# An eight-core transformer layer: value projection by column group, denominators moved by VectorE, output weights requested block by block

## The edit

Value jobs run group by group: all 16 tiles of group 0, then of group 1, and so on; the DMAs of group 1's weights wait for input tiles 9, 11, 13 and 15. Denominators are moved by two VectorE copies ahead of the reciprocal, and the normalisation is placed one step earlier. `xnf` is laid out by token group, so that each 16 KB block of `wo` covers one token group; block `og` waits only for that group's projections of the last pair. Blocks 0 and 1 are requested in the last pair but one, 2 and 3 in the last. The first four residual tiles are requested in the last pair but one. Output units start at step 5 of the last pair, 8 matmuls to a step, instead of at step 10 with 10 to a step.

```diff
-LAG = 7
-V_JOBS = ([job for i in range(TT + LAG)
-           for job in ([(0, i)] if i < TT else []) + ([(1, i - LAG)] if i >= LAG else [])]
-          + [(og, tt) for og in (2, 3) for tt in range(TT)])
+V_JOBS = [(og, tt) for og in range(4) for tt in range(TT)]
...
-FILL_LAST = [0] * 10 + [10 * i for i in range(0, 11)]
+FILL_LAST = [0] * 5 + [8 * i for i in range(0, 16)]
...
-    xnf = at("xnf", 0, [P, DC, T], BF16)
+    xnf = at("xnf", 0, [P, NQG, DC, 512], BF16)
...
             for c in range(4):
+                if og == 1:
+                    tt = 9 + 2 * c
+                    e.wait_ge(s_ldx[tt % 4], 16 * (tt // 4 + 1))
                 e.dma_start(wv[og % 2][:, 4 * c:4 * c + 4, :],
...
-        e.wait_ge(s_ldx[3], 16)
...
         def normalize(G):
-            e.wait_ge(s_rs, 32 * (G + 1))
+            e.wait_ge(s_oc, 2 * (G + 1))
+            if G:
+                e.wait_ge(s_nm, n)
+            for h in range(2):
+                e.tensor_copy(rs[64 * h:64 * h + 64, :],
+                              oc[64 - 64 * h:128 - 64 * h, G % 2, h, :]).then_inc(s_rs, 1)
+            e.wait_ge(s_rs, 2 * (G + 1))
             e.reciprocal(rs[:, :], rs[:, :]).then_inc(s_nm, 1)
...
-            if ends_query_group(S - 3):
-                normalize(query_group(S - 3))
+            if ends_query_group(S - 2):
+                normalize(query_group(S - 2))
...
+                if qg == 1 and fc + 2 == FC:
+                    load_out_weights(e, 0)
+                if qg == 2 and fc + 2 == FC:
+                    load_out_weights(e, 1)
                 if qg == 0 and fc + 1 == FC:
-                    load_out_weights(e)
+                    load_out_weights(e, 2)
+                    load_out_weights(e, 3)
...
-        def shift(G):
-            e.wait_ge(s_oc, 2 * (G + 1))
-            if G:
-                e.wait_ge(s_nm, 3 * G)
-            e.dma_start(rs[0:64, :], oc[64:128, G % 2, 0, :]).then_inc(s_rs, 16)
-            e.dma_start(rs[64:128, :], oc[0:64, G % 2, 1, :]).then_inc(s_rs, 16)
...
-            if S == (FC - 1) * NS + 3:
-                load_out_bias(e)
+            if S == (FC - 2) * NS + 3:
                 for U in range(4):
                     load_residual(e, U)
+            if S == (FC - 1) * NS + 1:
+                load_out_bias(e)
...
-    def load_out_weights(e):
-        e.wait_ge(s_qk, 8 * FC)
+    def load_out_weights(e, og):
+        e.wait_ge(s_qk, 8 * (FC - 1) + 2 * og + 2)
         e.wait_ge(s_v, len(V_JOBS))
-        for og in range(4):
-            for c in range(4):
-                e.dma_start(wo[:, og, 4 * c:4 * c + 4, :],
-                            dwo[og, :, c * 2048:(c + 1) * 2048]).then_inc(s_ldwo[og], 16)
+        for c in range(4):
+            e.dma_start(wo[:, og, 4 * c:4 * c + 4, :],
+                        dwo[og, :, c * 2048:(c + 1) * 2048]).then_inc(s_ldwo[og], 16)
```

More of the change, by code:

```diff
@@ L303, in val_tensor @@
                     e.wait_ge(s_wv[og % 2][dc // 4], 16 * (og // 2 + 1))
-                ins = e.matmul(pa[n % NVB][:, :], xnf[:, dc, tt * P:(tt + 1) * P], wv[og % 2][:, dc, :],
+                ins = e.matmul(pa[n % NVB][:, :], xnf[:, tt // 4, dc, (tt % 4) * P:(tt % 4 + 1) * P], wv[og % 2][:, dc, :],
                                start=(dc == 0), stop=(dc == DC - 1))
@@ L322, in x_copies @@
                 e.wait_ge(s_tp, 2 * tt + g + 1)
-                e.tensor_copy(xnf[:, g * 8:(g + 1) * 8, tt * P:(tt + 1) * P],
+                e.tensor_copy(xnf[:, tt // 4, g * 8:(g + 1) * 8, (tt % 4) * P:(tt % 4 + 1) * P],
                               ptp[g][:, :].rearrange("p (c f) -> p c f", c=8)).then_inc(s_tpc, 1)
@@ L418, in project @@
                 e.wait_ge(s_rp, 4 * (gg - 2) + 2)
-        ins = e.matmul(pf[gg % 2][:, :], wqk[fc % 2][:, k, dc, :], xnf[:, dc, tg * 512:(tg + 1) * 512],
+        ins = e.matmul(pf[gg % 2][:, :], wqk[fc % 2][:, k, dc, :], xnf[:, tg, dc, :],
                        start=(dc == 0), stop=(dc == DC - 1))
@@ L633, in att_sync @@
             load_table(e, 1, tg)
-        for S in range(NSTEP + 3):
-            if ends_query_group(S - 2):
-                shift(query_group(S - 2))
+        for S in range(NSTEP + 1):
             for gg in (groups_of(S - 1) if S else ()):
@@ L674, in load_residual @@
         tt, og = unit_tile(U)
+        if U == 0:
+            e.wait_ge(s_qk, 8 * (FC - 1))
         if U >= 4:
```

## The computation

```python
def layernorm(x): return (x - mean(x)) / sqrt(var(x) + 1e-5)
# per core: x [2048 tokens, 2048]; 32 heads of 64
qkv = layernorm(x) @ Wqkv + b_qkv
q, k, v = rope(q), rope(k), v                    # rotary on 32 of each 64
p = softmax(causal(q @ (k / 8).T))
x = x + (p @ v) @ Wout + b_out
h = silu(layernorm(x) @ Wg.T) * (layernorm(x) @ Wu.T)   # 8-bit weights
x = x + h @ Wd.T
```

## Where the time went without the edit

| What | Value |
| --- | --- |
| Measured times | 4125.7, 4145.81 (median), 4425.5 us |
| Profiled execution | 4124.3 us, span of slowest core 4122.7 us |
| TensorE busy (PE) | 4042.2 us, 98% |
| VectorE busy (DVE) | 1737.0 us, 42% |
| ScalarE busy (ACT) | 1016.4 us, 25% |
| Value stage | to 276.8 us, when the last value job ends |
| Attention, pairs 3 to 15 | 419 to 1139 us, 13 pairs |
| Last pair and output projection | 1139 to 1440 us |
| 1180 to 1190 us | PE busy 0.00 us, granted clock 0.68 |
| `wo` DMAs | 16 of 512 KB, median 34.2 us from issue to landing |
| Feed-forward stage | from 1440 us to the end |

### One profiled run, no edit

One profiled execution on the slowest core, in us unless ns is written; L12 is line 12 of the kernel. 1 busy time (PEld: TensorE's weight loads), 2 busy tenths in 40 slices (PEclk: granted clock), 3 DMA queues, 4 the chain that ended last, 5 costly groups with the idle time before them and its releaser, 6 DMA issues.

```text
span 4122.7 us, 54083 instructions; the slowest of 8 cores (4109.2 to 4122.7 us)
## 1 busy us (share of the span) xinstructions
PE 4042.2 (98%) x19552; PEld 1796.3 (44%) x19552; DVE 1737.0 (42%) x2474; ACT 1016.4 (25%) x1120; POOL 481.4 (12%) x823
## 2 busy tenths in 40 slices
PE   6999999999979999999999999999999999999999
PEld 3443333333324444444444444444444444444444
DVE  6337777777734444432124443104444212444311
ACT  3007888888840011110001110001111000011000
POOL 0001221211110011111111111111111111111110
PEclk9999999999989999999999999999999999999999
DMA  9213333333286665445675554666545566555565
GB/s 235 42 30 76 78 80 78 74 74 71 67 166 173 163 206 164 148 150 160 186 209 170 153 153 143 180 192 200 157 150 153 155 187 189 154 153 153 153 187 150
DMA packets 274050, 594.00 MB, mean 144 GB/s; under 512 B 15360, under 2 KB 15360, under 8 KB 269312
## 3 DMA queue, kind: packets, MB, share of 16 engines
q0 software_dynamic: 211856, 436.27, 37.3%
q1 hardware_dynamic: 61936, 154.27, 14.2%
HBM read 372.41 MB, written 33.55 MB: 98 GB/s over the span
## 4 chain that ended last, share of the span: by engine, by line
PE 90%; DMA 5%; DVE 2%; issue 1%; ACT 1%; SPq 0%; DVEq 0%; POOL 0%; ACTq 0%; POOLq 0%
PE pa L857 43%; PE pa L872 21%; PE pf L419 11%; PE pa L304 5%; PE sAB L478 4%; DMA xresb<-x 3%; PE oA L499 3%; PE oB L499 3%; DMA rs<-oc 1%; DMA wv<-wv_t 1%; DVE xresb L711 1%; DVE xresb L714 1%; ACT eb L537 0%; DVE rs L561 0%; PE ptp L788 0%
## 5 line engine op out<-in xcount | busy, mean ns | idle before, releaser
L857 PE MATMUL pa<-xn2f_a,wring 128*128 128x512 bf16 x4096 | 887.4, 379 | 4.2 <-DVE xresb L714 4.2
L872 PE MATMUL pa<-wring,h_sb 128*128 128x512 bf16 x4096 | 885.3, 379 | 0.0
L857 PE MATMUL pa<-xn2f_b,wring 128*128 128x512 bf16 x4096 | 885.2, 379 | 0.0
L537 ACT ACTIVATE eb<-sAB,consts 128x1024 bf16<-128x1024 f32 (+3 forms) x640 | 662.2, 1077 | 193.6 <-PE sAB L478 192.0
L969 ACT ACTIVATE sil<-gl,gs_sb 128x512 f32<-128x512 f32 x256 | 183.8, 723 | 2033.6 <-DVE gl L907 2033.4
L857 PEld LDWEIGHTS pa<-xn2f_a,wring 128*128 128x128 bf16 x4096 | 400.7, 98 | 486.8 <-issue 6.5
L872 PEld LDWEIGHTS pa<-wring,h_sb 128*128 128x128 bf16 x4096 | 400.8, 98 | 482.3
L857 PEld LDWEIGHTS pa<-xn2f_b,wring 128*128 128x128 bf16 x4096 | 400.6, 98 | 482.3
L419 PE MATMUL pf<-xnf,wqk 128*128 128x512 bf16 x2048 | 492.9, 380 | 0.0
L914 DVE TENSOR_TENSOR usb<-pa,hsr 128x512 f32<-128x512 f32 x256 | 177.1, 692 | 466.2 <-PE pa L857 466.2
L907 DVE TENSOR_TENSOR gl<-pa,hsr 128x512 f32<-128x512 f32 x256 | 175.9, 691 | 453.9 <-PE pa L857 445.6
(11 more groups left out here) (62 smaller groups left out, 1931.6 us busy)
## 6 DMA issues: line engine op xcount, KB each, us to landing
wring<-wg_t POOLq DMA_DIRECT2D x128, 1024.0 KB, 5.3
wring<-wu_t POOLq DMA_DIRECT2D x128, 1024.0 KB, 5.3
wring<-wd_t POOLq DMA_DIRECT2D x128, 1024.0 KB, 5.3
tab<-rope_t SPq DMA_DIRECT2D x64, 512.0 KB, 3.6
xbuf<-x SPq DMA_DIRECT2D x16, 1024.0 KB, 12.4
wqk<-wqk_t POOLq DMA_DIRECT2D x16, 1024.0 KB, 11.1
rs<-oc SPq DMA_DIRECT2D x128, 128.0 KB, 2.4
xresb<-x SPq DMA_DIRECT2D x64, 256.0 KB, 4.8
```

The lines of the kernel that those rows point to most:

```text
L537: e.activation(eb[:, n % NEB, :, o:512], sAB[n % 2][:, :, o:512], AF.Exp, bias=C_NEG4, scale=C_8TH).then_inc(s_ex, 1)
L857: ins = e.matmul(pa[n % NBANK][:, :], w[:, dc, j * P:(j + 1) * P], xn2f[tg % 2][:, dc, :], start=(dc == 0), stop=(dc == DC - 1))
L872: ins = e.matmul(pa[n % NBANK][:, :], h_sb[:, 8 * q8 + i, ts * P:(ts + 1) * P], w[:, i, :], start=(q8 == 0 and i == 0), stop=(q8 == 7 and ...
```

## Timing with the edit

Run time stayed within half a per cent, down by 0.43%.

The kernel after takes 0.9957 of the time before, with a 95% interval of 0.9939 to 0.9974: 18 us faster, between 11 and 25. Some executions of both kernels ran with whole groups of cores at a lower granted clock; they are left out here, and without them the median is 4107.4 us after (ten runs) against 4122.2 us before (six runs).

The account below looks back on a forecast made before the run. TensorE was taken to bound the kernel almost everywhere; 4124.3 us + 13.6 for the value stage - 31 for the last pair gave 4107 us, put at 4112 because timed runs lie somewhat above the profiled one, range 4090 to 4138.

Parts of the forecast that it names:

- +13.6 for the value stage: Value stage: nine pairs of jobs now split, each costing 1.5 us more, in all about +13.6 us.
- -31 for the last pair: Last pair: 44 us lost before, 13 us left after the denominator DMA chain goes, counted as -31 us.
- +5: Whole kernel: timed runs lie somewhat above the profiled one, so 4112 us instead of 4107.
- 44 us are lost before: Last pair before feed-forward at 1440 us: TensorE loses 44 us in waits and at a lower clock.
- 13 us will be left: Last pair after the change: 13 us still lost to unfilled first steps and residual loads.
- 257 us: TensorE work from 1139 us to feed-forward: attention, 64 units of 3.45 us, about 8 us of transposes and sums.
- chain of denominator DMAs: Last pair: denominator DMAs stand behind output weights, one for 20.25 us; copies, early weights and early units remove this.
- VectorE, forecast to add nothing: Steady attention: copies raise VectorE from 535 to about 608 of 720 us, under TensorE, so nothing is added.
- 0.70 us each: VectorE: two half-width copies per query group at about 0.70 us each, 90 us in all.
- The way to a slower kernel that the forecast named: Attention: longer normalisation holds back rotary work and projections about 1 us in each of 64 query groups, some 4170 us.

## Afterwards

### Why the prediction was right in its direction, and where it missed

**The outcome and its main cause.** The kernel became 0.43% faster (ratio 0.9957, 0.9939 to 0.9974), because TensorE stood still less in the last pair of heads: from its first scores to its last attention matmul that pair took 85.2 to 86.1 us on the eight cores before, and 63.2 to 63.3 us after, with the same matmuls in it. The whole stretch from the first query-key matmul to feed-forward fell from 1155.5 to 1130.7 us on the median core. The largest part is that VectorE moves the denominators. With them on DMAs again, the normalisation one step later and all else as in the kernel after, that stretch was 1155.5 us; with the output units started late as well, so that none of them waits for its operand, it was 1148.5 us, against 1133.1 us with VectorE copies. Before, a 128 KB transfer of denominators needed 2.3 us in quiet traffic, but 10.44 and then 20.25 us beside the 8 MB of output weights. VectorE waited for it ahead of its other work, so a finished output unit was not evicted, and TensorE lost 15.5 us at once. The column-group order of the value projection took 13.7 us of the gain back.

**Which steps failed.** The forecast was a sum: 4124.3 us, +13.6 for the value stage, -31 for the last pair, +5 because timed runs lie above the profiled one, which makes 4112 us. The value-stage term came true. The forecast change of 12 us came out at 18 us by the ratio and 15 by the medians. The -31 was mis-sized: measured -24.8 us on the median core and -26.2 between the slowest cores of the two profiles. The +5 had the wrong sign: the timed runs of the kernel after have their median at 4107.4 us, 4.8 under its profiled execution of 4112.2. That the sum without the +5, 4107 us, is the measured median is luck: the gain was taken 5 us too large, and the timed runs lay 5 us lower than the profile.

**The value stage, forecast at +13.6 us: right.** The forecast counted nine pairs of jobs that are now split, each at the cost of the overlap with a second job, 1.5 us. The value stage grew from 277.4 to 291.1 us, +13.7. With the interleaved order put back in the kernel after, it ended at 277.9 us and the median span fell from 4103.4 to 4092.2 us. Of the 5.86 us of a tile alone TensorE has 3.63 us of value matmuls in the chain; the other 2.2 us are VectorE copies (0.40, 0.24 and 0.69 us) and the steps between them.

**The last pair, forecast at -31 us: right in mechanism, too large in size.** The step was: 44 us are lost before, 13 us will be left. Work after the start of the last pair is 257 us by that forecast. On the slowest core before (core 5) 44.7 us were lost, as read; on the slowest core after (core 7, another one) 18.6 us were left and not 13. On the median core 37 us were lost before (1155.5 - 861.4 - 257) and 12 are left. So the 13 us for unfilled steps and residual loads fits the median core, and the 44 us does not. Of the slowest core's excess over the median before, 8.0 us, 7.4 lie in the output projection after attention (216.0 us against 208.6). TensorE waits there 9.6 us for the eviction of units by VectorE, which itself waits for residual tiles; on the other cores it waits 2.3 to 8.0 us, mostly near 4. After, it is there again: 7.5 us on the slowest core, 1.0 to 3.9 on the others. The change leaves these waits alone.

**One bundle where there were three parts.** The forecast named copies, early weights and early units together as what removes the chain of denominator DMAs. Taken apart, from 1155.5 us: copies alone 9.9 us; early weights and residual tiles alone 7.0 us; both 22.4 us; early units 2.4 us more with the copies, and 7.0 us lost without them. By core spans over many executions, with the value order taken out, the same steps are 13, 9.5 (16 cores only), 22 and 4.4 us, and 6 us lost. So the profiles would have the first two parts worth 5.5 us more together than apart, and the spans nothing; that surplus is not shown. The forecast did not see that early weights move the bulk traffic to the pair before, where denominators by DMA then took 16 and 23 us in the chains of the slowest cores. Without the copies, early loads shortened the last pair by 14.6 us and lengthened the pairs before it by 6.1.

**VectorE, forecast to add nothing: right, with the copies overpriced.** The forecast took 0.70 us each from a multiplication of the same shape; they took 423 ns, 44.0 us instead of 73 over 104 copies. VectorE's 535 of 720 us in steady attention became 583, not 608 as forecast, and TensorE stayed at 716.5 of 720. The way to a slower kernel that the forecast named, rotary work held back by 1 us in each of 64 query groups, did not come about: the first fifteen pairs took 861.4 us before and 861.5 after. The Trainium skill, "VectorE: DVE Perf Modes", section "Mode 2×_2P — use both read ports for one tensor", says that a one-source fp32 copy within SBUF can run at two elements per cycle while a two-source op cannot; the trace agrees in direction, 423 ns against 725 ns for 64x512.

**The clock, which the forecast counted only as part of the 44 us.** Before, TensorE did nothing from 1180 to 1190 us; its granted clock was 0.68 in that stretch and 0.50 in the next (the column ahead of the last two):

```profile
1180.00:1190.00 10.00, 0.00 (x0) 0.00 (x0) 1.86 (x1) 0.36 (x1) 0.00 (x0) 0.68 1.06 201
1190.00:1200.00 10.00, 5.26 (x14) 1.66 (x16) 6.14 (x8) 0.00 (x0) 0.00 (x0) 0.50 1.03 173
```

0.50 is the lower of the two levels, 1.2 GHz, in place of 2.4. After, the drop is short: 0.94 from 1154 to 1165 us, 0.73 from 1165 to 1175, then 1.00. TensorE's timeline there (start us, us, engine, line):

```profile
1164.20 0.50 PE L477 MATMUL sAB<-qk 64*128 64x384 bf16 x2 [1.82 <-ACT eb L536]
1164.63 0.61 PE L498 MATMUL oA<-eb,vaug 128*128 128x512 bf16 x1
1165.04 0.63 PE L498 MATMUL oB<-eb,vaug 128*128 128x512 bf16 x1
1165.46 0.63 PE L498 MATMUL oA<-eb,vaug 128*128 128x512 bf16 x1
1165.89 0.63 PE L498 MATMUL oB<-eb,vaug 128*128 128x512 bf16 x1
```

Starts are 0.42 us apart here, against 0.22 us in the steady stretch, after several waits for ScalarE of 0.3 to 1.8 us in steps that have no fill. Over the span the mean granted clock rose from 0.996 to 0.999. The Trainium skill, "TensorE: Matmul & The Clock Gate", section "Part 1: The HAM clock gate (the "warmup" mystery)", gives 426.7 and 215.7 ns between matmuls of 512 columns at the two levels; by that, the trace agrees.

**What stays open.** The 20.25 us transfer of the kernel before stood behind both the weights and, on its own queue, the output bias and four residual tiles. The transfer before it, of 10.44 us, was requested ahead of the bias and tiles and so had only weights ahead of it. How much of the rest belongs to the queue of its own was not separated. Nor were early weights separated from early residual tiles, nor the copies from the normalisation one step earlier that came with them. The Trainium skill, "DMA: Bandwidth & Descriptors", section "Queues, rings and completion order", says that the same 16 engines serve all queues, alternating between them by packet. Between 1160 and 1190 us packets of the weights' queue took 77.3% of the engines' time and those of the other 26.4%: both moved data at once, which agrees with shared engines but does not show the alternation.

### What to carry to other kernels

A small on-chip DMA that stands ahead of an engine's other work costs what the traffic of that moment makes it cost: 2.3 us in quiet, 8 to 23 us beside bulk loads. When an engine with time to spare can do the move in 0.42 us, take it off the DMAs before rescheduling the bulk loads: moving the loads first moved part of the delay with them (6.1 of 14.6 us here). When removing an interleaved second stream of work, read the pace of one item with and without it: the difference times the number of items (here 1.5 us x 9) was the cost, almost to the microsecond. Take lost time from the median core as well as from the slowest, for the difference between them may belong to something that the change leaves alone.

### What the runs showed of the hardware that I had not expected

A VectorE copy of 64x512 f32 between partition halves took 423 ns on average, where the two-source multiplication with operands of that shape took 701 and 725 ns in the same stretch of the two kernels. With the interleaved value order put back in the kernel after, two cores of a die ran at 0.81 of the clock from some 45 to 190 us, which made their value stage end at 302 us instead of 278, while the other two cores of that die stayed at 1.00.
